# Silu as one ScalarE function in pairs between table loads, and more of u*B on GpSimd

## The edit

Silu becomes one ScalarE function that reads the bank and writes `xs` or `sz`; VectorE's `silu` and `gate` jobs, the halving of weights that the Tanh form needed, and the semaphore between the two engines go. Since the Silu table is not that of Exp, the jobs come in pairs: two halves of a tile behind one table load, and the next decay loads the Exp table again. The slots of the other jobs are moved to suit (pairs of Softplus and Ln too), slots may be fractions, and the jobs of a step are sorted by them. GpSimd makes u*B in 184 steps, 32 more than before.

```diff
-BY_POOL = {ROWS: (2, 8, 13, 17, 19, 23, 26, 30, 31, 37, 47),
-           FWD: (3, 7, 9, 11, 13, 15, 16, 17, 20, 25, 27, 31, 42),
-           BWD: (5, 7, 10, 11, 15, 16, 19, 21, 23, 27, 31, 33, 41, 43)}
+BY_POOL = {ROWS: (2, 6, 9, 10, 12, 16, 19, 21, 23, 26, 30, 31, 34, 38, 46),
+           FWD: (2, 5, 8, 9, 11, 14, 16, 17, 19, 22, 25, 30, 31, 39, 42),
+           BWD: (1, 2, 5, 6, 10, 16, 17, 20, 21, 25, 31, 35, 37, 41, 44, 47)}
...
-        out.append((at["xr"][u] + 2, "silu", u))
+        out.append((at["silu"][u], "silu", u))
...
-            out.append((at["z"][u] + 1, "gate", u))
+            out.append((at["z"][u | 1] + 0.5, "gate", u))
...
-PREP = dict(xr=(0, 2, 4, 6, 8, 10), skip=(14, 16, 16), dbl=(13, 16),
-            dt=(22, 23, 34, 34, 27, 26), exp=(26, 38, 31), ln=(30, 39, 33), u=(31, 42, 34),
-            z=(18, 20, 22, 24, 25, 28))
+PREP = dict(xr=(0, 2, 4.5, 6.5, 8.5, 10.5), silu=(4, 4, 8.5, 8.5, 12.5, 12.5), skip=(14, 16, 16), dbl=(14.5, 18),
+            dt=(25, 25, 34, 34, 30, 30), u=(26, 35, 31), z=(20, 22, 24, 24, 27, 27))
...
-            def table(name, tanh=False):
+            def table(name):
 
-                if loaded[0] != name and not (name == "exp_and_others" and loaded[0] == "natural_log_exp_and_others" and not tanh):
+                if loaded[0] != name and (name, loaded[0]) != ("exp_and_others", "natural_log_exp_and_others"):
                     nc.scalar.preload_act_table_set(name)
                     loaded[0] = name
...
-                if name == "xr":
+                if name == "silu":
...
-                    src = full(unit_for(name, kind, pair, i))
-                    table("exp_and_others", tanh=True)
-                    bias = sm[:, m_of(k), 4:5]
-                    nc.scalar.activation(half(xs[:, k, :], j), src, ACT.Identity, bias=bias)
-                    nc.scalar.activation(src, src, ACT.Tanh, bias=bias).then_inc(th_ready, 1)
+                    u = unit_for(name, kind, pair, i)
+                    src = full(u)
+                    table("silu_and_others")
+                    empty(u, nc.scalar.activation(half(xs[:, k, :], j), src, ACT.Silu, bias=sm[:, m_of(k), 4:5]))
...
-                elif name == "z":
-                    src = full(unit)
-                    table("exp_and_others", tanh=True)
-                    nc.scalar.activation(half(sz_of(kind, pair, k), j), src, ACT.Copy)
-                    nc.scalar.activation(src, src, ACT.Tanh, scale=0.5).then_inc(th_ready, 1)
+                elif name == "gate":
+                    u = unit_for(name, kind, pair, i)
+                    src = full(u)
+                    table("silu_and_others")
+                    empty(u, nc.scalar.activation(half(sz_of(kind, pair, k), j), src, ACT.Silu))
...
-                if name == "silu":
-                    u, q = unit_for(name, kind, pair, i), use_of["xr", kind, pair, i]
-                    dve.wait_ge(th_ready, q + 1)
-                    v = half(xs[:, k, :], j)
-                    nc.vector.scalar_tensor_tensor(out=v, in0=bank[:, u % 2, :], scalar=1.0, in1=v,
-                                                   op0=ALU.add, op1=ALU.mult).then_inc(evacuated[u % 2], 1)
-                elif name == "gate":
-                    u, q = unit_for(name, kind, pair, i), use_of["z", kind, pair, i]
-                    dve.wait_ge(th_ready, q + 1)
-                    v = half(sz_of(kind, pair, k), j)
-                    nc.vector.scalar_tensor_tensor(out=v, in0=bank[:, u % 2, :], scalar=1.0, in1=v,
-                                                   op0=ALU.add, op1=ALU.mult).then_inc(evacuated[u % 2], 1)
-                elif name == "constants":
+                if name == "constants":
```

More of the change, by code:

```diff
@@ L1 @@
 import itertools
+import math
 import numpy as np
@@ new lines @@
+POST = {ROWS: dict(gated=(2, 2, 7), w_out=(13, 13, 14, 14), var=(20, 22, 23, 23, 32, 33, 33, 34),
+                   log=(25, 25, 37, 37), rstd=(26, 26, 38, 38), norm=(27, 28, 39, 40), centre=(30.5, 30.5, 31, 31),
+                   affine=(42, 43)),
+        BWD: dict(gated=(0, 2, 4), w_out=(13, 13, 14, 15))}
+LATER = {"skip": (0, 1, 2), "dt": {4: 1, 5: 1, 2: 6, 3: 6}, "u": {2: 3, 1: 8}}
+LATER_Z = (9, 9, 10, 10, 11, 11)
+SECOND_ROWS = dict(xr=(12, 14, 16.5, 18.5, 20.5, 22.5), silu=(16, 16, 20.5, 20.5, 24.5, 24.5), skip=(26, 28, 30),
+                   dbl=(26, 29), dt=(35, 35, 42, 42, 38, 38), u=(36, 43, 39), z=(37, 37, 40, 40, 44, 44))
@@ L141 @@
 FAST_POST = dict(gated=(1, 2, 4), w_out=(6, 7, 9, 9), var=(7, 9, 9, 9, 17, 18, 20, 21), log=(9, 11, 20, 21),
                  rstd=(11, 13, 22, 22), norm=(11, 13, 22, 24), centre=(14, 14, 16, 16), affine=(23, 26))
-FIRST_IMAGE = dict(xr=(28, 29, 31, 32, 34, 35), skip=(42, 43, 45),
-                   dbl=(38, 41), dt=(47, 48, 50, 52, 48, 49), exp=(49, 52, 51), ln=(51, 56, 51),
-                   u=(61, 63, 62), z=(1, 3, 5, 7, 9, 11))
+FIRST_IMAGE = dict(xr=(28, 29, 31, 32, 34, 35), silu=(30, 30, 33, 33, 36, 36), skip=(42, 43, 45),
+                   dbl=(38, 41), dt=(47, 47, 52, 52, 48, 48), u=(61, 63, 62), z=(1, 1, 2, 2, 3, 3))
@@ L146 @@
+FIRST_BACK = dict(PREP, xr=(4, 6, 8.5, 10.5, 12.5, 14.5), silu=(8, 8, 12.5, 12.5, 16.5, 16.5), skip=(12, 14, 17),
+                  dbl=(19.5, 23.5), dt=(27, 27, 34, 34, 31, 31), u=(28, 35, 32))
+SECOND_POST = dict(POST[ROWS], w_out=(17, 17, 18, 18))
 CONSTANTS = 18.5
@@ L155, in item @@
         slots = [[] for _ in range(STEPS)]
-        for f in fills:
-            for s, *job in f:
-                slots[s].append(tuple(job))
+        for s, *job in sorted((x for f in fills for x in f), key=lambda x: x[0]):
+            slots[math.floor(s)].append(tuple(job))
         return {"kind": kind, "pair": pair, "slots": slots}
@@ L167, in plan @@
     now, later = load(0, -2) + load(1, -1) + [(CONSTANTS, "constants", ROWS, 0, 0)], []
-    first = dict(PREP, xr=(0, 1, 2, 3, 4, 5), dbl=(12, 13), z=LATER_Z)
+    first = dict(PREP, xr=(0, 1, 2, 3, 4, 5), silu=(2, 3, 4, 5, 6, 7), dbl=(12, 13), z=LATER_Z)
     for s, name, kind, pair, i in fills_prep(ROWS, 0, first):
@@ L189, in plan @@
             parts.append(item(ROWS, p, fills_post(BWD, p - 2), fills_prep(FWD, p - 1)))
-        fills = [fills_post(ROWS, p), fills_prep(BWD, p - 1)]
+        fills = [fills_post(ROWS, p, SECOND_POST if p == 1 else None), fills_prep(BWD, p - 1, FIRST_BACK if p == 1 else None)]
         if p == 1:
@@ L199, in plan @@
     parts.append(alone(fills_post(BWD, PAIRS - 1)))
-    step = unit = use = 0
+    step = unit = 0
     for part in parts:
@@ L207, in plan @@
                 takes = name in BANKED
-                tanh = name in ("xr", "z")
-                slot[n] = (name, kind, pair, i, unit if takes else None, use if tanh else None)
+                slot[n] = (name, kind, pair, i, unit if takes else None)
                 unit += takes
-                use += tanh
     return parts
@@ L285, in build_program @@
         s_sel, s_w, s_const, s_nega = sem("sel_made"), sem("weights_in"), sem("constants_ready"), sem("a_made")
-        s_halved, s_taps, taps_in = sem("small_halved"), sem("taps_folded"), sem("taps_in")
+        s_taps, taps_in = sem("taps_folded"), sem("taps_in")
         b_ready, b_used, b_made = sem("b_ready"), sem("b_used"), sem("b_made")
@@ L298, in build_program @@
         u_done = sem("u_done_rows")
-        th_ready = sem("tanh_ready")
         gated_done = {k: sem(f"gated_done_{k}") for k in (ROWS, BWD)}
@@ L324, in build_program @@
         a_slot = lambda g: dve_before[g] % A_RING
-        use_of = {j[:4]: j[5] for p in PARTS for slot in p["slots"] for j in slot}
-        made = {"silu": "xr", "gate": "z"}
         takes = lambda name: "xr_first" if name in ("xr", "silu") else "z" if name == "gate" else name
@@ L397, in _, with job @@
                          wpack[0:DT_ROWS, _cols["w_dt", 0][0]:].rearrange("p (l c) -> p l c", l=2)).then_inc(s_w, 16)
-            def job(name, kind, pair, i, unit, use):
+            def job(name, kind, pair, i, unit):
                 if name == "load":
@@ L608, in _ @@
                 nc.scalar.activation(neg_a[:, layer, :], col("a_log", layer), ACT.Exp).then_inc(s_nega, 1)
-            act.wait_ge(s_halved, 1)
             loaded = [None]
-            def table(name, tanh=False):
-                if loaded[0] != name and not (name == "exp_and_others" and loaded[0] == "natural_log_exp_and_others" and not tanh):
+            def table(name):
+                if loaded[0] != name and (name, loaded[0]) != ("exp_and_others", "natural_log_exp_and_others"):
                     nc.scalar.preload_act_table_set(name)
@@ L723, in _ @@
             nc.vector.memset(eps[:, :], EPS)
[L724 to L727, removed]
             def fold(layer):
@@ L732, in fold @@
                 x_l = a_ring[0:C, 0:1, layer * DI:(layer + 1) * DI].to_broadcast([C, TAPS, DI])
-                nc.vector.scalar_tensor_tensor(out=w_l, in0=w_l, scalar=0.5, in1=x_l, op0=ALU.mult, op1=ALU.mult).then_inc(s_taps, 1)
```

(4 more changed lines are left out.)

## What the kernel has to compute

```python
xz = u @ W_in
xr, z = jnp.split(xz, 2, axis=-1)
x = silu(causal_conv(xr, conv_w, 4 taps) + conv_b)
dt, Bm, Cm = split(x @ W_x, [6, 22])
delta = softplus(dt @ W_dt + b_dt)
A = -jnp.exp(A_log)
# step over t:
dA = jnp.exp(d_t[..., None] * A)
h = dA * h + (d_t * x_t)[..., None] * B_t[:, None, :]
y = einsum('bdn,bn->bd', h, C_t)
# then
y = (y + x * D) * silu(z)
return y @ W_out
```

## Baseline

| what | value |
|---|---|
| time, median of 3 runs | 2207.63 us (2203.9 to 2212.5) |
| the profiled execution, time | 2207.7 us |
| the profiled execution, span | 2205.9 us |
| VectorE (DVE) busy | 1956.4 us (89%) |
| GpSimd (POOL) busy | 1877.5 us (85%) |
| TensorE (PE) busy | 1843.4 us (84%) |
| ScalarE (ACT) busy | 1137.4 us (52%) |
| DMA queue 1, share of 16 engines | 58.9% |
| ScalarE's waits for a scan, before `a_ring` | 431.0 us |
| granted TensorE clock, mean | 0.931 |

### Profiler output for the unedited kernel

How to read it: one execution, slowest core, us unless ns; L and a number is a source line. 1 busy time by engine, 2 the same in 40 slices (tenths; PEclk the granted TensorE clock), 3 DMA queues, 4 the chain that set the end, 5 groups by cost and what they waited for, 6 DMA issues and landing times. The chain is left out here.

```text
span 2205.9 us, 16278 instructions
## 1 busy us (share of the span) xinstructions
PE 1843.4 (84%) x4490; PEld 707.5 (32%) x4490; DVE 1956.4 (89%) x1276; ACT 1137.4 (52%) x1256; POOL 1877.5 (85%) x820
## 2 busy tenths in 40 slices
PE   5697889798898899789789779869878888877877
PEld 2232233333333333233333333223323333222322
DVE  2998998879899998998799898999889899799995
ACT  2757464546546436534655644734574563453331
POOL 0887998879898997898889897889889889898995
PEclk9799999999999899999899899999999889989897
DMA  3556556546565755655655675564655675565673
GB/s 82 207 176 164 177 183 169 169 136 226 140 208 196 192 188 180 176 178 196 192 168 191 201 198 166 195 181 167 214 154 182 198 204 168 201 208 174 219 218 82
DMA packets 119591, 398.24 MB, mean 181 GB/s; under 512 B 17788, under 2 KB 22156, under 8 KB 119500
## 3 DMA queue, kind: packets, MB, share of 16 engines
q1 hardware_dynamic: 119500, 397.20, 58.9%
HBM read 386.70 MB, written 6.29 MB: 178 GB/s over the span
## 5 line engine op out<-in xcount | busy, mean ns | idle before, releaser
L883 POOL TENSOR_TENSOR ring<-ring,c_ring 128x1024 f32<-128x1024 f32 x576 | 1353.2, 2369 | 192.7 <-DVE ring L820 191.7
L493 PE MATMUL y_ps<-ring,wp 128*128 128x512 f32 x2304 | 1201.9, 635 | 54.0 <-DVE yv_rows L800 31.2
L820 DVE TENSOR_TENSOR_SCAN ring<-a_ring,b_ps 128x1024 f32<-128x1024 f32 x424 | 968.1, 2283 | 30.3 <-ACT a_ring L623 2.3
L493 PEld LDWEIGHTS y_ps<-ring,wp 128*128 128x128 f32 x2304 | 458.1, 203 | 534.6 <-issue 422.7
L786 DVE TENSOR_TENSOR b_ps<-u_ab,b_ps 128x1024 f32<-128x1024 f32 x256 | 310.4, 1213 | 83.6 <-PE b_ps L485 76.5
L623 ACT ACTIVATE a_ring<-delta_ab,neg_a 128x1024 f32<-128x1024 f32 x256 | 290.7, 1142 | 176.5 <-DVE ring L820 176.1
L820 DVE TENSOR_TENSOR_SCAN ring<-b_ps,b_ring 128x1024 f32<-128x1024 f32 x152 | 344.7, 2274 | 23.1 <-ACT b_ps L623 13.5
L877 POOL TENSOR_TENSOR b_ring<-u_ab,b_ring 128x1024 f32<-128x1024 f32 x128 | 305.5, 2386 | 60.8 <-DMA b_ring<-b_rows 60.7
L623 ACT ACTIVATE a_ring<-delta_m,neg_a 128x1024 f32<-128x1024 f32 x168 | 192.0, 1144 | 255.1 <-DVE ring L820 255.0
L485 PE MATMUL b_ps<-b_in,sel 96*128 96x512 bf16 x512 | 165.6, 407 | 90.0 <-DVE ring L820 89.2
L786 DVE TENSOR_TENSOR b_ps<-u_m,b_ps 128x1024 f32<-128x1024 f32 x168 | 203.0, 1208 | 26.7 <-PE b_ps L485 26.7
(11 more groups left out here) (83 smaller groups left out, 1064.0 us busy)
## 6 DMA issues: line engine op xcount, KB each, us to landing
c_ring<-c_rows SPq DMA_DIRECT2D x384, 512.0 KB, 4.8
c_ring<-c_rows SPq DMA_DIRECT2D x384, 256.0 KB, 4.1
b_ring<-b_rows SPq DMA_DIRECT2D x128, 512.0 KB, 4.7
b_ring<-b_rows SPq DMA_DIRECT2D x48, 256.0 KB, 5.2
out<-io SPq DMA_DIRECT2D x16, 192.0 KB, 2.3
io<-x SPq DMA_DIRECT2D x6, 384.0 KB, 4.7
b_in<-parts SPq DMA_DIRECT2D x36, 64.0 KB, 2.0
dt_in<-parts SPq DMA_DIRECT2D x72, 24.0 KB
```

The costliest lines, as they stand in the source:

```text
L493: nc.tensor.matmul(half(y_ps[:, :], j), ident, half(ring[:, g % RING, :], j), start=(n == 0), stop=(n == NS - 1)).then_inc(g_summed, 1)
L820: nc.vector.tensor_tensor_scan(out=h, data0=a, data1=b, initial=0.0, op0=ALU.mult, op1=ALU.add).then_inc(h_ready, 1)
L883: nc.gpsimd.tensor_tensor(r, r, c_ring[:, g % C_RING, :], ALU.mult).then_inc(g_ready, 1)
```

## Forecast, written ahead of the run

GpSimd was taken to set the end: 1954 us of work, 52 at the start, 73 for B rows, 20 others and 75 waiting for scans, in sum 2174 us, 1.5% below 2207.6, with a range from 2135 to 2225 us.

## Timing with the edit

New time over old: 0.9703, so faster.

The changed kernel takes 2142.52 us, the median of 4 runs (2141.31 to 2145.41), against 2210.07 us for the kernel before in the same series: a ratio of 0.9703, with a 95% interval from 0.9689 to 0.9718. The profiled execution has a span of 2143.4 us, 62.5 us less than that of before.

What follows compares the result with a forecast made beforehand.

Steps and rivals of the forecast that it cites:

- The waits for scans fall because VectorE has 121 us less to do.: GpSimd's 192 us wait for unfinished VectorE scans should fall to 40%, 75 us, GpSimd also arriving later.
- VectorE's work: On VectorE, 39 us of u*B products and 82 us of Silu-finishing operations go: busy time from 1956 to about 1835 us.
- GpSimd's bill: GpSimd's work plus idle time sets the kernel's end: 1877 us work and 328 us idle before, 2174 us in sum afterwards.
- start 52: GpSimd's idle time at the kernel's start: 55 us before, 52 us afterwards, as the first Silus are a little shorter.
- waits for rows of B from memory: GpSimd's idle time for B rows from memory: 61 us before, scaled by 184/152 to 73 us.
- others 20: GpSimd's remaining idle time, some 20 us before and taken as 20 us afterwards.
- 32 more steps on GpSimd: 32 u*B products of 2.39 us added to GpSimd, 76 us, its work rising to about 1954 us as the fuller engine.
- The other side: ScalarE's queue, held about 4 us per Silu pair, delays decays; scan waits stay 192 us, end about 2260; slower: chance 0.17.
- 70 more where 85 were taken: Extra ScalarE table loads around Silu pairs: up to 120 of 1.28 us, 85 taken, 109 us, bearable at 52% busy.

## Looking back

### Why the prediction was right, and where it was not

The kernel was predicted at 2174 us (range 2135 to 2225) and measured at 2142.5 us. The direction was right and the time lies in the range, but the gain was 65 us where 34 were forecast, and the reason given for it was not the main one.

- **The main cause of the gain.** Not the amount of work taken from VectorE by itself, but where operations stand in queues that run in a fixed order. VectorE starts a scan every 3.5 us (2.2 us where GpSimd makes u*B) unless something in front of it holds it up. Two things let the changed kernel keep closer to that. First, Silu no longer hands its bank half from ScalarE to VectorE: with the changed slots and lists but the old Tanh form the kernel took 2205.2 us; with Silu on ScalarE and 75.7 us of useless work put back on VectorE 2157.8 us. The hand-over cost 47 us in these slots at equal busy time of VectorE: after the first 60 us VectorE waited 34.3 us for ScalarE in the bank, where the other kernel does not wait at all, and 91.7 instead of 75.1 us for the rows of B that TensorE spreads. Second, the steps that GpSimd takes lie where the new slots leave room: 152 steps at the old places took 2211.8 us, 152 steps at new places 2160.2 us, 52 us less at the same work.
- **What the two are measured against.** These stalls are those of kernels that have only a part of the change. Against the kernel before, VectorE's idle time did not fall: it was 249.5 us and is 270.5 us, while its busy time fell by 83.5 us. It was 310.0 us with the old lists, 315.3 us with the new lists alone and 282.8 us with the new slots and lists and the old Silu. So work taken from VectorE became idle time wherever the order did not suit; the parts that suit each other let most of it through. One way through the runs adds up to the whole: from 2207.2 us the new lists cost 27, the new slots then gain 29, the hand-over 47 and the work of the 120 operations 15, which is 2142.5 us.
- **Two parts that gain only together.** The change with the old lists took 2211.8 us and the new lists alone 2233.8 us, against 2207.2 us before. A prediction that adds the worth of each part cannot find 2142.5 us.
- **"The waits for scans fall because VectorE has 121 us less to do."** This step failed in its reason, and that its size was right was luck: 75 us were forecast as 40% of the old wait, without a working for the 40%, and 71.7 measured. With VectorE 57 us lighter and the old lists the waits were 195.4 us. With 152 steps at new places they were 166.0 us in a kernel that was already 47 us faster than before, so most of the fall came with the 32 steps more on GpSimd, which then arrives later. With the 75.7 us put back into the changed kernel they were 82.4 us, and the time rose by only 15.3 us: VectorE's load was about a quarter of the gain.
- **VectorE's work, forecast 1835 us,** was 1872.9 us. The 120 operations that finished the Silus and the 32 products did go (120 us by the groups' rows); 24 us came back in another operation of VectorE's that was held up by GpSimd (last section), and the rest is overlap of neighbouring instructions, which busy time counts once.
- **GpSimd's bill.** The forecast was work 1954, start 52, waits for rows of B from memory 73, for scans 75 and others 20, in sum 2174 us. Measured: work 1944.8, start 55.8, B rows 29.4, C rows 21.4, scans 71.7, others 20.3, in sum 2143.4 us, the span. The mis-sized term is the wait for B rows: it was scaled with the number of steps (61 us times 184/152) and halved instead. It does not go by the number of steps: with 152 steps it was 60.7 us before, 43.0 us with the new slots and old places and 32.0 us with new slots and new places. A wait for C rows, 0.2 us before, was not foreseen.
- **32 more steps on GpSimd** take 39 us of products from VectorE and gain 18 us of time. VectorE's busy time fell by 25.5 us only, as the operation that GpSimd holds up took 12 us more. Its waits for GpSimd's products in `b_ring` rose from 3.7 us (152 steps at new places) to 31.3 us, its waits for TensorE's rows of B fell by 27.3 us, and its idle time in all rose by 9.5 us.
- **The other side, ScalarE's queue held by table loads in front of a decay,** was priced at 2260 us. In the changed kernel it did not come about: VectorE's scans waited 10.4 us for decays, against 15.8 us before. Loads rose from 117 to 187, 70 more where 85 were taken; with Tanh in place of Silu, which leaves 81 of them, the kernel took 2143.5 us, the same. With the old lists the mechanism is there, though smaller: 31.2 us of waits for decays that stand right behind a table load. In the trace a load takes 1.283 us, and behind each of the changed kernel's 186 loads of this kind the next function starts 0.01 us after it. The Trainium skill, in "ScalarE: Activation LUTs", section "What ACT_TABLE_LOAD costs", has the same 1283 ns and adds a drain of about 1380 ns to each switch. By that page the 70 more loads would hold ScalarE for an estimated 186 us instead of 90. The timeline of the changed kernel shows no such gap: a decay ends at 1196.35 us, the load starts at 1196.37, and the two Silus at 1197.66. The timeline there (start us, us, ..., [idle before]):

```profile
1195.20 1.15 ACT L616 ACTIVATE a_ring<-delta_ab,neg_a 128x1024 f32<-128x1024 f32 x1 [6.87 <-DVE ring L805]
...
1196.37 1.28 ACT L609 ACT_TABLE_LOAD   x1
...
1197.66 1.08 ACT L662 ACTIVATE sz_rows<-bank 128x512 f32<-128x512 f32 x2
```

What stays open: which of the moved slots brought the 29 us that slots alone gave between 2233.8 and 2205.2 us. In the kernel before, TensorE waited 4.1 us at one place for rows of `dt` that a DMA had not brought, with the spread of B behind it, and VectorE stood 5.4 us; the new slots put that product three steps later, but no run moved it alone. Open too is what the hand-over cost in the old slots, where VectorE's direct waits in the bank were 20.7 us after the first 60 us, and how far TensorE's granted clock (0.931 with the old Silu in the new slots, 0.940 with the extra work on VectorE) is cause or result; runs of the kernel before put an estimated 5 us of the 47 on it.

### What to carry to other kernels

Where every engine runs a fixed order and each is about 85% busy, busy time alone does not price a change: look at the spacing of the pacing operation (here the scan) step by step, and at what stands in front of it where it is late. Work moved between engines and the slots it is moved to are one decision; test the parts crosswise (each alone, both, and the old work put back off the path), as two halves that gain nothing can be worth 3% together. On the half idle ScalarE 106 function table loads cost nothing in the changed kernel, where handing a shared buffer on to the engine that paces the kernel cost 47 us; where the pacing engine waits for what stands behind the load, as with the old lists, the load does count.

### What the runs showed of the hardware that was not expected

One operation of VectorE in the scan loop has two inputs in SBUF, 128x1024 elements (`yv` += `xs` * D, 12 times). Its usual time is 1.27 us. Waiting inside the operation counts as busy time. The profile's answer for that line of the changed kernel (minimum, median, maximum in ns):

```profile
L824 DVE SCALAR_TENSOR_TENSOR yv_fwd<-xs,wp,yv_fwd x9: 1248/1269/10314, 459.7 to 1516.8; 128x1024 f32<-128x1024 f32 x9
L824 DVE SCALAR_TENSOR_TENSOR yv_rows<-xs,wp,yv_rows x3: 1248/1267/10661, 1842.3 to 1859.0; 128x1024 f32<-128x1024 f32 x3
```

The timeline around the longest:

```profile
1842.30 10.66 DVE L824 SCALAR_TENSOR_TENSOR yv_rows<-xs,wp,yv_rows 128x1024 f32<-128x1024 f32 x1
1842.57 2.35 POOL L850 TENSOR_TENSOR b_ring<-u_ab,b_ring 128x1024 f32<-128x1024 f32 x1
...
1844.89 2.33 POOL L856 TENSOR_TENSOR ring<-ring,c_ring 128x1024 f32<-128x1024 f32 x1
...
1847.19 2.38 POOL L850 TENSOR_TENSOR b_ring<-u_ab,b_ring 128x1024 f32<-128x1024 f32 x1
...
1849.49 2.38 POOL L856 TENSOR_TENSOR ring<-ring,c_ring 128x1024 f32<-128x1024 f32 x1
...
1855.23 2.35 POOL L856 TENSOR_TENSOR ring<-ring,c_ring 128x1024 f32<-128x1024 f32 x1 [3.36 <-DVE ring L805]
```

It begins while one GpSimd operation runs (1840.26 + 2.35 us), four more follow without a gap, and it ends 1.09 us after the last of them (1842.30 + 10.66 against 1849.49 + 2.38). GpSimd then stood still, as it needed VectorE's next scan. The Trainium skill, "SBUF — State Buffer", section "SBUF: two separate sides", states that an operation of VectorE with two SBUF inputs and one of GpSimd that reads SBUF exclude each other on a shared pair of ports for a whole instruction, the other waiting. The trace agrees with the exclusion (10.66 us for an operation of 1.27 us), and shows besides that VectorE's wait can last over several GpSimd operations. It need not. In the kernel before, three lines of another place:

```profile
482.00 2.36 POOL L877 TENSOR_TENSOR b_ring<-u_ab,b_ring 128x1024 f32<-128x1024 f32 x1 [4.58 <-DMA b_ring<-b_rows]
...
482.36 3.07 DVE L851 SCALAR_TENSOR_TENSOR yv_fwd<-xs,wp,yv_fwd 128x1024 f32<-128x1024 f32 x1
...
484.31 3.33 POOL L883 TENSOR_TENSOR ring<-ring,c_ring 128x1024 f32<-128x1024 f32 x1
```

Here too GpSimd's operations follow each other without a gap, but VectorE's ends 1.07 us after the first of them, and the second takes 3.33 us in place of its usual 2.35: VectorE had its turn and GpSimd waited. What decides between the two is not shown. The 12 operations took 22.5 us before and 46.6 us in the changed kernel; in other kernels with 184 GpSimd steps they took 21.2 us (new slots, old Silu) and 30.8 us (extra work on VectorE), so GpSimd's load alone does not set it. The scans and products of VectorE have one of their inputs in PSUM, and keep their 2.28 and 1.21 us in all kernels measured.
